# Attention and a routed feed-forward layer in fp32 on one core: tiles gathered as column quarters, expert weights in four slices split once per tile step

## What was changed

A tile is now gathered by four indirect DMAs on GpSimd, each of 128 pieces of one quarter of a row, straight into the layout that the block transpose reads; the scratch tensor, its stores and its loads are gone, and the row numbers of the quarters are made in routing with four more matmuls. An expert's weights lie in DRAM as four slices of [128, 1088]; each tile step loads one raw slice into one of four stage buffers, ScalarE copies the high part out of it, VectorE subtracts the low part, and GpSimd splits no expert in the loop. Every expert gets at least four tiles, so that its slices are all there in time, and there are two weight buffers in place of three. The shared layer's second matrix goes through the same steps as a seventeenth expert, so the combination no longer splits it. In place of zero tiles written at the end of the expert outputs, the attention loop copies the input `x` (4.19 MB) over the spare part of them once for each of three batches.

```diff
+TILES_MAX = TILES_MIN + (E - T // (T // TOPK)) * SLICES        # 112
@@ attention_phase, SP, in the loop over batches
                 sp.dma_start(r_t[:], x_d[b]).then_inc(res_in, 16)
+                sp.dma_start(spare_d[b - 1], io["x"]).then_inc(spare_in, 16)
@@ routing_phase
-                then(dve.tensor_scalar(e_f["tiles"][:], e_i[:], 1.0, None, ALU.max))
+                then(dve.tensor_scalar(e_f["tiles"][:], e_i[:], float(SLICES), None, ALU.max))
...
+            pool.wait_ge(sources_ready, 1)
+            pool.wait_ge(sh.u_ready, 2 * SC)
+            for t in range(QUAD):
+                gather_sides(pool, mem, later.xs[t], later.sources[:, t, :], keep["loaded"][t])
...
+                sp.dma_start(later.stage[v][:], io["we"][SLICES + v]).then_inc(keep["stage_in"][v], 16)
@@
-def load_sides(eng, mem, later, t, v, sem):
...
+def gather_sides(pool, mem, xs, sources, sem):
+    rows = mem["xn2"].rearrange("n (a c) -> (n a) c", c=P)
+    for g in range(QUAD):
+        pool.indirect_dma_start(xs[:, g, :], None, rows, bass.IndirectOffsetOnAxis(
+            ap=sources[:, g:g + 1], axis=0)).then_inc(sem, 16)
@@ expert_phase, SP
+            def step(t, v):
+                sp.wait_ge(slice_split, t + 1)
+                sp.dma_start(stage[v][:], io["we"][number(sp, t + QUAD, "slice", SLICES, (E + 1) * SLICES - 1)]
+                             ).then_inc(stage_in[v], 16)
@@ expert_phase, GpSimd
             def step(t, v):
-                gather(v, column[v][:])
-                flag = number(pool, t, "turn", 0, 2)
-                with pool.If(flag > 0):
-                    split_expert(pool, later, base, w_ready, D)
...
-                    with pool.If(flag > 1):
-                        load(base, number(pool, t, "expert", 0, E - 3) + 2)
...
+                pool.wait_ge(column_made, t + 1)
+                pool.wait_ge(x_turned, t + 1)
+                wait(pool, held, t)
+                hold(nc, nc.gpsimd, keep).then_inc(held, 1)
+                gather_sides(pool, mem, xs[v], column[v][:], loaded[v])
@@ expert_phase, ScalarE, at the end of a step
+            def slice_high(t, v):
+                wait(act, slice_split, t)
+                act.wait_ge(stage_in[v], (t + (QUAD - v)) * 4)
+                at = number(act, t, "slice_at", 0, (BUFFERS * SLICES - 1) * SLICE)
+                act.activation(part(later.w_hi, P, at, 0, SLICE), stage[v][:], ACT.Copy).then_inc(slice_hi, 1)
@@ expert_phase, VectorE
+            def slice_low(t, v):
+                dve.wait_ge(slice_hi, t + 1)
+                at = number(dve, t, "slice_at", 0, (BUFFERS * SLICES - 1) * SLICE)
+                dve.tensor_tensor(part(later.w_lo, P, at, 0, SLICE), stage[v][:], part(later.w_hi, P, at, 0, SLICE),
+                                  ALU.subtract).then_inc(slice_split, 1)
             def step(t, v):
                 turn(t + 1, (v + 1) % QUAD)
                 if later_than(t, 0):
+                    slice_low(t - 1, (v - 1) % QUAD)
                     turn_h(t - 1, 1 - u)
                 low(t + 1, 1 - u)
@@ expert_phase, TensorE
-                e = number(pe, t, "expert", 0, E - 1)
...
-                pe.wait_ge(w_ready, e + 1)
+                wait(pe, slice_split, t - 1)
@@ combining_phase, GpSimd
-            pool.wait_ge(keep["last_down_in"], 64)
-            split_down(pool, *down, later.last_d_raw, True, down_ready)
-            for c in range(4, NT):
+            for c in range(NT):
                 gather(c)
```

More of the change, by code:

```diff
@@ L746, in persistent @@
     keep["slots"] = small("token_slots", [P, NT, TOPK], I32)
-    keep["index"] = small("slot_tokens", [P, TILES_MAX + AHEAD], I32)
     keep["last"] = small("last_quad", [P, 1], I32)
[L749 to L755, removed]
+    for n in ("at", "slice", "slice_at"):
+        keep[n] = small("tile_" + n, [P, TILES], I32)
     keep["phase_at"] = small.at
@@ L763 @@
 WE = W13 + W2 + D
-PHASE_SMALL = 4864
-BUFFERS = 3
+SLICE = WE // SLICES
+PHASE_SMALL = 5344
+BUFFERS = 2
 HN = NT * TOPK // 2
@@ L786, in __init__ @@
         self.w_hi, self.w_lo, self.w_raw = sb.split("expert", [P, BUFFERS * WE])
+        self.first_hi, self.second_hi, self.first_lo, self.second_lo, self.stage_at = (at + 4 * k * WE for k in range(5))
+        self.stage = [sb(f"stage{v}", [P, SLICE], F32) for v in range(QUAD)]
         self.rest_at = sb.at
-        self.xg = [sb(f"xg{v}", [P, D], F32) for v in range(QUAD)]
         self.xs = [sb(f"xs{v}", [P, P // SIDE, P], F32) for v in range(QUAD)]
-        self.behind_xg = sb.at
-        self.first_hi = at
@@ L805, in __init__ @@
[L805 to L821, removed]
+        self.behind_first = over.at
+        over = Sbuf(nc, self.second_lo)
@@ new lines, in __init__ @@
+        self.d_hi, self.behind_d = over("shared_down_hi", [P, SC, D], F32R), over.at
+        sources = 4 * QUAD * (TILES_MAX + 2 * QUAD)
+        self.top = nc.sbuf_usable_end // 32 * 32 - sources
+        self.sources = Sbuf(nc, self.top)("slot_sources", [P, TILES_MAX + 2 * QUAD, QUAD], I32)
+        at = self.end_at = self.top - 4 * SC * D
+        self.d_lo, self.d_raw = Sbuf(nc, at)("shared_down_lo", [P, SC, D], F32R), Sbuf(nc, at)("shared_down_raw", [P, SC, D], F32)
+        self.last_d_hi, self.last_d_lo = (w[:, 0:SC * D].rearrange("p (c n) -> p c n", n=D) for w in (self.w_hi, self.w_lo))
@@ L824 @@
+        over = Sbuf(nc, self.end_at)
+        self.last_xs = [over(f"last_xs{i}", [P, D], F32) for i in range(IT)]
+        self.free = [(at, 4 * WE) for at in (self.second_hi, self.second_lo, self.stage_at)]
 class Shared:
@@ L978, in load_expert, with split_expert @@
 def load_expert(eng, w, base, io, e, sem):
[L980 to L988, removed]
+    eng.dma_start(w[:, base:base + WE].rearrange("p (i n) -> p i n", i=SLICES),
+                  io["we"][e * SLICES:(e + 1) * SLICES].rearrange("i p n -> p i n")).then_inc(sem, 16)
+def split_expert(eng, later, base, sem, width):
+    for at in range(0, WE, width):
+        hi, lo, raw = (part(w, P, base, at, min(width, WE - at)) for w in (later.w_hi, later.w_lo, later.w_raw))
         last = eng.tensor_tensor(lo, raw, hi, ALU.subtract)
@@ L1015, in routing_phase @@
                     [keep["first_xs_in"], [sem(f"xs{i}_in") for i in range(IT)]], "b_")
[L1016 to L1022, removed]
+        rest = [Sbuf(nc, at) for at in (sh.end, later.behind_d)]
+        acc = [rest[k // 2](f"acc{k}", [P, D], F32) for k in range(IT)]
+        side_hot = rest[0]("side_hot", [P, QUAD, P], F32)
+        assert rest[0].at <= later.end_at and rest[1].at <= later.stage_at
+        over = Sbuf(nc, later.behind_last)
         larger, equal = over("b_rank_larger", [P, IT, E], F32), over("b_rank_equal", [P, IT, E], F32)
@@ L1025, in routing_phase @@
         assert over.at <= later.first_xs_at
-        over = Sbuf(nc, later.second_lo)
+        over = Sbuf(nc, later.stage_at)
         row_hot = over("slot_hot", [P, NT * TOPK, P], F16)
[L1028 to L1040, removed]
+        assert over.at <= later.rest_at
+        over = Sbuf(nc, later.first_xs_at)
+        tile_hot = [over(f"tile_hot{k}", [P, HN, TILES_MAX], F16) for k in range(2)]
+        assert over.at <= later.first_lo
+        over = Sbuf(nc, later.first_xs_at)
+        grid, found = over("grid", [P, TILES, E], F32), Sbuf(nc, later.second_hi)("slot_tokens", [P, TILES_MAX], F32)
+        assert over.at <= later.first_lo - 4 * NT * E
+        over = Sbuf(nc, later.behind_first)
+        f = {k: over("r_" + k, [P, E, NT], F32) for k in ("upto", "slot", "afresh")}
         level = over("b_rank_level", [P, IT, E, E], F16)
-        assert over.at <= later.second_hi + 4 * WE
+        f["one"] = Sbuf(nc, later.first_lo - 4 * NT * E)("r_one", [P, NT, E], F32)
+        assert over.at <= later.first_lo - 4 * NT * E
         small = Sbuf(nc, keep["phase_at"])
@@ L1048, in routing_phase @@
         e_i = small("e_int", [P, E], I32)
-        m3 = small("by_three", [P, TILES_MAX], I32)
-        t_g = small("per_tile_too", [P, TILES_MAX], F32)
+        side, side_i = small("side", [P, 1], F32), small("side_i", [P, 1], I32)
+        t_g, t_i = small("per_tile_too", [P, TILES], F32), small("per_tile_i", [P, TILES], I32)
         hi_i, lo_i = small("tile_no_i", [P, NT * TOPK], I32), small("row_no_i", [P, NT * TOPK], I32)
@@ L1133, in _ @@
             split_down(pool, later.d_hi, later.d_lo, later.d_raw, True, down_ready)
-            pool.wait_ge(hi_in["first"], 32)
-            pool.wait_ge(raw_in["first"], 32)
+            pool.wait_ge(hi_in["first"], 16)
+            pool.wait_ge(raw_in["first"], 16)
             split_expert(pool, later, 0, first_ready, D)
[L1138 to L1146, removed]
+            pool.wait_ge(sources_ready, 1)
+            pool.wait_ge(sh.u_ready, 2 * SC)
+            for t in range(QUAD):
+                gather_sides(pool, mem, later.xs[t], later.sources[:, t, :], keep["loaded"][t])
         @block.scalar
@@ L1217, in weights @@
```

(135 more changed lines are left out.)

105 lines of the change are left out of this document (39 added, 66 removed).

## The computation

```python
# B=4 sequences of S=512 tokens (T=2048), D=512, 16 experts of width 352, top 4, shared width 704
x = x + tanh(g_xattn) * attention(layernorm(x), keys and values from [ctx, ctx])   # one head
x2 = layernorm(x).reshape(T, D)
shared = (silu(x2 @ W1s.T) * (x2 @ W3s.T)) @ W2s.T
probs = softmax(x2 @ Wg.T);  topk_w, sel = top_k(probs, 4)
for each token and each of its 4 experts e:
    routed += topk_w * ((silu(x2 @ W1[e].T) * (x2 @ W3[e].T)) @ W2[e].T)
out = x + tanh(g_ffn) * (shared + routed)
```

## Where the time went without the edit

| | us |
|---|---|
| median of 3 runs (lowest to highest) | 1184.23 (1182.91 to 1184.87) |
| the profiled execution: its own time / its span | 1180.43 / 1178.5 |
| TensorE matmul busy | 1087.8 (92%) |
| VectorE busy | 535.3 (45%) |
| ScalarE busy | 276.4 (23%) |
| GpSimd busy | 510.7 (43%) |
| DMA moved | 241.68 MB, mean 205 GB/s |
| mean granted TensorE clock | 0.967 of full speed |

### Profiler output for the unedited kernel

One profiled execution on the slowest core, in us unless ns is written; L12 is line 12 of the kernel. 1 busy time (PEld: TensorE's weight loads), 2 busy tenths in 40 slices (PEclk: granted clock), 3 DMA queues, 4 the chain that ended last, 5 costly groups with the idle time before them and its releaser, 6 DMA issues. The chain is left out here.

```text
span 1178.5 us, 19426 instructions
## 1 busy us (share of the span) xinstructions
PE 1087.8 (92%) x5378; PEld 915.3 (78%) x5379; DVE 535.3 (45%) x944; ACT 276.4 (23%) x576; POOL 510.7 (43%) x632
## 2 busy tenths in 40 slices
PE   3999999999999959898979999999899999979997
PEld 3888778878878727676878888898898988967775
DVE  2243463445336257864333333334334333336846
ACT  1231132122113011111223333233233333331110
POOL 4720201202200246020666575567757775628752
PEclk9999999999999969899989999999999999988998
DMA  9411320311211446147978889887898999866775
GB/s 343 192 72 72 129 87 3 139 71 71 107 71 34 189 155 224 45 153 223 341 266 273 306 293 317 279 285 272 319 311 286 322 313 316 274 188 220 241 240 158
DMA packets 109825, 241.68 MB, mean 205 GB/s; under 512 B 13216, under 2 KB 52128, under 8 KB 101600
## 3 DMA queue, kind: packets, MB, share of 16 engines
q0 software_dynamic: 21504, 123.48, 29.6%
q1 hardware_dynamic: 77920, 98.89, 25.1%
q10 hardware_dynamic: 10368, 18.88, 4.4%
HBM read 182.49 MB, written 58.72 MB: 205 GB/s over the span
## 5 line engine op out<-in xcount | busy, mean ns | idle before, releaser
L989 POOL TENSOR_TENSOR expert_lo<-expert_raw,expert_hi (+1 forms) x144 | 181.6, 1295 | 54.5 <-DMA expert_raw<-we_rest 42.7
L88 PE MATMUL c_ps_u<-expert_hi,xT_hi 128*128 x576 | 193.1, 335 | 4.0 <-DVE xT_lo L1520 4.0
L88 PE MATMUL c_ps_u<-expert_hi,xT_lo 128*128 x576 | 186.4, 324 | 0.0
L88 PE MATMUL c_ps_u<-expert_lo,xT_hi 128*128 x576 | 185.8, 322 | 0.0
L88 PE MATMUL c_ps_y<-expert_hi,hT_hi 128*128 (+1 forms) x216 | 88.8, 411 | 29.1 <-DVE hT_lo L1525 29.1
L88 PEld LDWEIGHTS c_ps_u<-expert_hi,xT_hi 128*128 128x128 f32 x576 | 109.0, 189 | 5.6 <-issue 4.6
L88 PEld LDWEIGHTS c_ps_u<-expert_lo,xT_hi 128*128 128x128 f32 x576 | 109.6, 190 | 0.0
L88 PEld LDWEIGHTS c_ps_u<-expert_hi,xT_lo 128*128 128x128 f32 x576 | 109.0, 189 | 0.0
L1515 DVE STREAM_TRANSPOSE xT<-xs 128x512 f32<-128x512 f32 x73 | 51.5, 706 | 88.9 <-DMA xs<-bounce_dram 87.2
L88 PE MATMUL c_ps_y<-expert_hi,hT_lo 128*128 (+1 forms) x216 | 88.1, 408 | 0.0
L88 PE MATMUL c_ps_y<-expert_lo,hT_hi 128*128 (+1 forms) x216 | 88.0, 407 | 0.0
(11 more groups left out here) (263 smaller groups left out, 2356.7 us busy)
## 6 DMA issues: line engine op xcount, KB each, us to landing
expert_hi<-we POOLq DMA_DIRECT2D x16, 1920.0 KB, 8.1
expert_raw<-we POOLq DMA_DIRECT2D x14, 1920.0 KB, 13.1
xs<-bounce_dram SPq DMA_DIRECT2D x304, 64.0 KB, 2.3
y_dram<-y ACTq DMA_DIRECT2D x72, 256.0 KB, 3.9
bounce_dram<-xg SPq DMA_DIRECT2D x72, 256.0 KB, 2.8
ctxT_hi<-ctxT POOLq DMA_DIRECT2D x4, 1024.0 KB, 7.5
ctxT_raw<-ctxT SPq DMA_DIRECT2D x4, 1024.0 KB, 5.7
ctx_raw<-ctx SPq DMA_DIRECT2D x4, 1024.0 KB, 4.9
```

The lines of the kernel that those rows point to most:

```text
L88: last = pe.matmul(out, a[i], b[j], start=(n == 0), stop=(n == 3 * len(pairs) - 1))
L989: last = eng.tensor_tensor(lo, raw, hi, ALU.subtract)
```

## A guess before measuring

TensorE bounds the expert stage, with gaps from late tiles. Savings of 25 us (gaps), 5 (slow start), 5 (clock) and 5 (combination), less 5 for the copies' stalls, made about 35 us: 1149 us, between 1130 and 1172.

## Timing with the edit

Run time went down by 2.8%.

| | before | after |
|---|---|---|
| median of 4 runs, us (lowest to highest) | 1184.43 (1182.91 to 1184.87) | 1150.49 (1148.04 to 1155.51) |
| ratio, 95% interval | | 0.972 (0.969 to 0.976) |
| profiled execution: its own time / its span, us | 1180.43 / 1178.5 | 1155.51 / 1153.8 |
| DMA moved, MB | 241.68 | 182.79 |

The changed kernel is 33.9 us faster by the medians, and 24.7 us shorter by the two profiled spans: the execution that was profiled is the slowest of the four after.

What follows compares the result with a forecast made beforehand.

Steps and rivals of the forecast that it cites:

- What bounds the loop: Expert stage: TensorE bounds it, busy 94.9 of 100 us, with gaps of 29.1 us before the down products waiting for VectorE.
- GpSimd's split of 11 us: Expert loop before: an expert's split holds GpSimd some 11 us, next gathers queue behind it, and VectorE waits 87.2 us.
- 6.45 us without gaps: Expert loop: TensorE's time for a tile step once its gaps are gone, against about 6.8 us with them.
- GpSimd's four gathers 5.9 us: Expert loop, each step: four gathers, each 1.0 us busy plus 0.4 us idle at worst; fits, barely.
- the slice on VectorE 1.8 us: Expert loop, each step: a 1088-column slice adds 1.8 us to VectorE's about 2.6 us, staying under 6.4 us.
- The tile count, 72: Expert loop: 72 tiles as before, the first 14 experts with four or five each, the last two sharing eight.
- The rival, a loop bound by gathers at 7 us a step: Expert loop: four gathers take GpSimd over 7 us a step; with copies' stalls about 1200 us; chance of slower 0.10.
- 25 us for the gaps: Expert loop: removing TensorE's gaps, 5% of some 500 us, saves 25 us.
- 5 for the slow start: Start of the expert loop, with 10.9 us idle from 520 to 600 us: 5 us saved.
- 5 for the clock: TensorE's granted clock, 0.97 in the expert stage before: a steadier clock saves perhaps 5 us.
- the combination, 5 us faster: Combination stage: without its split on GpSimd it saves perhaps 5 us.
- The copies: Attention loop: each 4.19 MB copy stands ahead of the next x_t load; stalls cost 5 us.

## Review

### Why the prediction came out where it did

The kernel took 1150.49 us where 1149 was predicted. The direction and what bounds the loop were right; one term of the sum had the wrong sign, one was missing, and the reason for the old loop's gaps was a part of the real one.

- **What bounds the loop.** The prediction said: TensorE, whose gaps come from tiles that reach VectorE late. The trace after bears it out. VectorE stood idle 88.9 us ahead of its transposes before and 0.0 after, TensorE's wait before the down products fell from 29.1 to 2.4 us, and the loop fell from 496.2 to 457.4 us.
- **Why the tiles were late.** The prediction blamed GpSimd's split of 11 us, behind which the next gathers queue. **The main cause is a longer series in GpSimd's queue, once an expert: the split, both weight loads, and the gathers behind them.** Where an expert has four tiles (6 of 14 rounds), the next split waited until the raw weights had landed, 13.2 us after their issue: 26.9 us a round, where TensorE at 6.24 us a step needs 25.0. Where it has five (8 rounds), the split waited for no load, but the fifth gather waited some 10 us until the first one behind the loads had landed and been stored: 33.8 us a round, where TensorE needs 31.2. Together that is 32 of the loop's 38.8 us.
- **What shows it.** Without the split the old kernel took 1157.8 us instead of the 1185.7 measured beside it, and VectorE's wait for tiles fell from 87.2 to 55.4 us. Without the raw load, with a split of 9 us and the scratch tensor kept, it took 1139.8 us: VectorE waited 5.9 us, TensorE had no gap from 600 to 1000 us, and the loop took 459.1 us. So the scratch tensor, which the change also removes, was not what held the loop. With that load's bytes put back on GpSimd's queue and no split waiting for them, the kernel took 1157.1 us (beside 1182.5), with 52.6 us of VectorE's wait and a loop of 478.9 us. With them on ScalarE's queue it took 1152.8 us, with 12.8 and 472.4 us. So of the 37 us between 459.1 and the old loop's 496.2 some 20 come with the bytes ahead of the gathers, and the rest with the split's wait for them and about 2 us of the split. Crowded DMA engines alone are at most 13 of the 20, and less by what that run brought itself, 39.1 us in which ScalarE waited for its copies; how much less stays open. The Trainium skill, "DMA: Bandwidth & Descriptors", section "Issuing engines are not separate DMA queues", says that DMAs issued by different engines run on the same 16 DMA engines and interleave there. The trace agrees in that gathers landed in 7.8 us with the bytes on ScalarE's queue and in 6.2 without them; behind the same bytes in their own queue they took 11.1 us.
- **What a step costs.** Predicted: 6.45 us without gaps, GpSimd's four gathers 5.9 us, the slice on VectorE 1.8 us. Measured: 6.24 us, 5.4 us (1.36 us with the idle time before it, four times) and 1.30 us. The tile count, 72, was right, and in the loop GpSimd had only some 0.6 us a step to spare, so "barely" was right too. The rival, a loop bound by gathers at 7 us a step, didn't come. The 6.45 us were the old loop's busy time per step, and that fell too.
- **The sum in the loop.** 25 us for the gaps, 5 for the slow start and 5 for the clock were predicted; the loop gave 38.8 us. TensorE's idle time in it fell by 27.2 us (30.7 to 3.5), a little less than the 30 for gaps and start. Its busy time fell by 11.6 us for the same matmuls (465.5 to 453.9), more than double the 5: the granted clock was 0.97 over the old loop and 0.99 over the new one, which ran at 1.00, the 2.4 GHz level, from 600 to 1000 us.
- **The term that failed: the combination, 5 us faster.** It came out 1.7 us slower. The split is gone from GpSimd there, but the expert stage now ends later: GpSimd waits for the last stage loads until 1030.6 us and then drains for 6.6 us, while TensorE waits 8.8 us. With that wait moved to ScalarE the drain took the same 6.6 us from 1021.7 us on, TensorE's wait was 3.2 us and the combination took 121.7 us, 3.2 less than before the change; the whole time fell by 2 us, within the noise.
- **The term that was missing: routing, 10.1 us slower.** The prediction put nothing for the change there. The trace shows 2.7 us more wait for the operand of 64 list products on VectorE, these products in 4.9 us instead of 2.5 (112 columns instead of 80, and a granted clock of 0.68 instead of 1.00, behind 3.2 us without work), four more products twice over (1.0 us), and 3.8 us more wait ahead of the first expert product (7.8 instead of 4.0). There GpSimd issues 16 gathers until 565 us and has drained at 567.2 us, after every other engine of the stage. These were read from the traces and not tried one by one.
- **The copies.** 5 us were predicted. The x_t loads behind them landed in 18.0 to 19.7 us instead of 6.7 to 8.0, VectorE waited 5.3 us for them, and attention ended 2.3 us later in these two traces. In the traces of all runs the old attention stage ended between 431.6 and 434.5 us and the new one between 435.8 and 438.4, so the copies may well have cost the 5 us. The Trainium skill, "DMA: Bandwidth & Descriptors", section "Queues, rings and completion order", says that on each DMA engine the descriptors of a queue are consumed in ring order; the landing times agree.

Put together, the prediction's 35 us became 24.7 in the profiled spans: 3.8 more from the loop, 2.7 less for the copies, 10.1 lost in routing and 6.7 missed in the combination. The medians differ by 33.9, because the profiled execution of before was 4.0 us under its median and the one of after 5.0 over. So the closeness of 1150.5 to 1149 is partly luck: by the spans the prediction is 10 us off, with errors of 10 us in routing and 7 in the combination.

### What to carry to other kernels

When work, the loads for the next round and the gathers behind them stand in one queue, add up the round and compare it with the bottleneck's: 26.9 us against 25.0, and 33.8 against 31.2, were most of the loss. Look at every wait of the round, and not only at the first that fits: there were two kinds here, and the more frequent one was not at the split. Ask also in which queue the bytes stand before blaming their sum: at 307 GB/s the new loop had no gap, and the old one at 296, whose gathers stood behind the loads, had gaps. And price the edges of a stage as well as its loop: longer lists, a queue of gathers and a drain at the end were most of the 14 us that were lost again of 39.

### What the runs showed of the hardware that was not expected

GpSimd's drain at the end of a stage took 6595 ns both when it started at 1030.6 us, with all of the stage's loads landed, and when it started at 1021.7 us, with only its own gathers landed; in the kernel before it took 2026 ns. What sets its length stays open: in the kernel before without its raw weight load, with no more gathers, it took 8884 ns. In the changed kernel it was hidden only where GpSimd was done early. And a subtraction on GpSimd that reads one tensor twice took 9.05 us for an expert's nine pieces, against 11.1 to 11.6 us with two different operands; with as many bytes moved as before it still took 9.05 us.
